# First expert started inside the tail of the state-space and router stage: earlier weight splits, another memory plan, the last routing steps between its products

### What is the reference?

```python
h = h + _L1_attn_ref(_layernorm(h), B_w, C_w, log_A, D_param)      # state-space scan
x = _layernorm(h)                                                  # (G=8 groups, S=552 tokens, M=256)
logits = einsum('GSM,ME->GSE', x, router_w)                        # 8 experts
dispatch, combine = _gating_top2(logits, C=140)                    # two choices, 140 slots per group and expert
expert_inputs = einsum('GSEC,GSM->EGCM', dispatch, x)
hidden = gelu(einsum('EGCM,EMH->EGCH', expert_inputs, w0)) * einsum('EGCM,EMH->EGCH', expert_inputs, w1)   # H=1368
out = einsum('EGCM,GSEC->GSM', einsum('EGCH,EHM->EGCM', hidden, wo), combine)
h = h + out
```

### What was edited?

The row buffers of `h` and `rows` stay in place longer, and the expert's buffers are laid around them with gaps: `whi` and nine of eleven `wlo` pieces no longer overlap what the stage still uses. Nine up-weight pieces are split in steps 2 to 4. The pipeline ends after step 15; its remaining work is written out. Some of it runs between the last step and the first expert, and the rest (the last logits, the choices and slots of groups 5 to 7, the last two pieces of `wlo`) between the first expert's eleven up-product steps, through X and O banks of PSUM. The first rows are loaded as soon as groups 0 to 2 are scattered and eleven chunks of `h` are stored. In the first expert the next chunk's rows are transposed before the third down tile, not before the first. The next expert's up-weights are loaded before its down-weights' wait. GpSimd's scatter order is unchanged.

```diff
-        whi = sbuf(ctx, "whi", [P, 2 * KD, H], F32R)
-        wlo = sbuf(ctx, "wlo", [P, 2 * KD, H], F32R)
+        H_EARLY = 11
+        WL_EARLY = 9
+        mhi, mlo, wohi, gap0, wolo, gap1, wlo_late, gap2, whi, wlo[0:9], row_buffers(0), gl, hm, ys, gap3, ...
 @block.sync
-            load_expert(sp, 0)
-            with sp.Fori(0, NCH) as c:  # store h, then
-            sp.wait_ge(s["h_out"], 16 * NCH)
-            sp.wait_ge(s["rt"], G * RT_ALL)
-            for j in range(NJ):
-                sp.wait_ge(scattered[j], 16 * 2 * TPG * min(GPC, G - GPC * j))
-                load_rows(sp, 0, j)
+            load_up(sp, 0)
+            load_down(sp, 0)
+            with sp.Fori(0, H_EARLY) as c:
+                sp.wait_ge(s["res_added"], c + (2 * NCH + 1))
+                sp.dma_start(out_tiles[:, bass.ds(c * TPC, TPC), :], tiles(h, c)).then_inc(s["h_out_a"], 16)
+            sp.wait_ge(scattered[0], 16 * 2 * TPG * GPC)
+            load_rows(sp, 0, 0)
+            for c in range(H_EARLY, NCH):
+                sp.wait_ge(s["res_added"], c + (2 * NCH + 1))
+                sp.dma_start(out_tiles[:, c * TPC:(c + 1) * TPC, :], tiles(h, c)).then_inc(s["h_out_b"], 16)
+            sp.wait_ge(scattered[1], 16 * 2 * TPG * GPC)
+            load_rows(sp, 0, 1)
+            sp.wait_ge(s["w_lo"], NH)
+            load_up(sp, 1)
+            sp.wait_ge(scattered[2], 16 * 2 * TPG * (G - 2 * GPC))
+            load_rows(sp, 0, 2)
+            sp.wait_ge(s["wo_lo"], NH)
+            load_down(sp, 1)
 @block.tensor
-            pipeline(ssm, END)
+            pipeline(ssm, NCH)
-            pe.wait_ge(s["rt"], G * RT_ALL)
-            gx_transpose(0, 0, True)
+            state_term(NCH - 1, 1)
+            pe.wait_ge(s["res_added"], R0 + NCH - 2)
+            gx_transpose(0, 0, True)
+            logits(NCH - 4, 0)
+            router_transpose(NCH - 3)
+            pe.wait_ge(s["gx_lo"], 1)
+            back_transpose(pe, R0 + NCH - 2, 3 * NCH - 1)
+            pe.wait_ge(s["lg_taken"], NCH - 3)
+            def late(i):          # after up-product step i of the first chunk
+                if i == 0:
+                    pe.wait_ge(s["res_added"], R0 + NCH - 1)
+                    back_transpose(pe, R0 + NCH - 1, 3 * NCH - 1)
+                    pe.wait_ge(s["rx_done"], NCH - 2)
+                elif i == 1:
+                    pe.wait_ge(s["res_added"], R0 + NCH)
+                    count_tokens(LAST - 2, late_before, late_counts)
+                    logits(NCH - 3, 1, late_logits)
+                    pe.wait_ge(s["res_sb"], R0 + NCH)
+                    router_transpose(NCH - 2, O)
+                elif i == 3:
+                    logits(NCH - 2, 0, late_logits)
+                    router_transpose(NCH - 1, O)
+                elif i == 5:
+                    logits(NCH - 1, 1, late_logits)
+                elif i == 6:
+                    pe.wait_ge(s["rt"], (LAST - 2) * RT_ALL + RT_TAKEN)
+                    count_tokens(LAST - 1, late_before, late_counts)
 ...
+                        if first and j == 0 and t == 1:
+                            pe.wait_ge(s["rt"], (LAST - 1) * RT_ALL + RT_TAKEN)
+                            count_tokens(LAST, late_before, late_counts)
+                        if first and t == 2:
+                            if j == 0:
+                                pe.wait_ge(s["rt"], LAST * RT_ALL + RT_TAKEN)
+                                pe.wait_ge(s["lg_taken"], NCH)
+                            next_rows()
 @block.vector (ssm step c; ScalarE has the same loop for whi)
+                if 2 <= c <= 4:
+                    for i in range(3 * c - 6, 3 * c - 3):
+                        split_w(0, i)
+            def late(i):
+                if i == 1:
+                    take_counts(LAST - 2, late_before, late_counts)
+                    place(LAST - 2)
+                elif i == 2:
+                    take_logits(NCH - 3, late_logits)
+                    less_max(LAST - 1)
+                    dve.wait_ge(s["so_ps"], NCH)
+                    split_w(0, WL_EARLY)
+                elif i == 3:
+                    split_w(0, WL_EARLY + 1)
+                    take_meta(0, 0)
+                elif i == 4:
+                    take_logits(NCH - 2, late_logits)
+                    choose(LAST - 1)
+                elif i == 6:
+                    take_logits(NCH - 1, late_logits)
+                elif i == 7:
+                    take_counts(LAST - 1, late_before, late_counts)
+                    place(LAST - 1)
+                elif i == 8:
+                    less_max(LAST)
+                elif i == 9:
+                    choose(LAST)
+                if i >= 5:
+                    for w in range(2 * i - 10, min(2 * i - 8, NH)):
+                        split_wo(0, w)
```

More of the change, by code:

```diff
@@ L220, in fusion_kernel, with row_buffers @@
         pre.close()
-        assert 4 * 4 * KD * H <= 4 * NTILE * D, "w0 and w1, split before the rows are dispatched, fit in the place of h"
-        whi = sbuf(ctx, "whi", [P, 2 * KD, H], F32R)
-        wlo = sbuf(ctx, "wlo", [P, 2 * KD, H], F32R)
[L226 to L232, removed]
+        H_EARLY = 11
+        WL_EARLY = 9
+        mhi = sbuf(ctx, "mhi", [P, NH, NC], F32R)
+        mlo = sbuf(ctx, "mlo", [P, NH, NC], F32R)
+        wohi = sbuf(ctx, "wohi", [P, NH, D], F32R)
+        gap0 = sbuf(ctx, "gap0", [P, 1232])
+        wolo = sbuf(ctx, "wolo", [P, NH, D], F32R)
+        gap1 = sbuf(ctx, "gap1", [P, 800])
+        wlo_late = [sbuf(ctx, f"wlo{i}", [P, 2 * KD, HT[i][1]], F32R) for i in range(WL_EARLY, NH)]
+        gap2 = sbuf(ctx, "gap2", [P, 5096])
+        whi = sbuf(ctx, "whi", [P, 2 * KD, H], F32R)
+        wlo = [sbuf(ctx, f"wlo{i}", [P, 2 * KD, HT[i][1]], F32R) for i in range(WL_EARLY)] + wlo_late
+        gr, gate, tix, gxhi, gxlo = ([None] * NJ for _ in range(5))
+        def row_buffers(j):
+            gr[j] = sbuf(ctx, f"gr{j}", [SMAX, ST, ROW])
+            gxhi[j] = sbuf(ctx, f"gxhi{j}", [P, KD, NC], F32R)
+            gxlo[j] = sbuf(ctx, f"gxlo{j}", [P, KD, NC], F32R)
+            gate[j] = sbuf(ctx, f"gate{j}", [SMAX, ST])
+            tix[j] = sbuf(ctx, f"tix{j}", [SMAX, ST], U32)
+        row_buffers(0)
         gl = [sbuf(ctx, f"gl{i}", [P, NC]) for i in range(2)]
         hm = [sbuf(ctx, f"hm{i}", [P, NC]) for i in range(2)]
-        mhi = sbuf(ctx, "mhi", [P, NH, NC], F32R)
-        mlo = sbuf(ctx, "mlo", [P, NH, NC], F32R)
         ys = [sbuf(ctx, f"ys{i}", [SMAX, D]) for i in range(ST)]
+        gap3 = sbuf(ctx, "gap3", [P, 200])
+        row_buffers(1)
+        row_buffers(2)
         def psum(name):
@@ L346, in load_expert, with load_down @@
                              w[one].rearrange("e (k p) h -> (e p) k h", p=P)).then_inc(s["w_load"], 16)
+        def load_down(sp, e):
+            one = bass.ds(e, 1)
             full = NH - 1
@@ L802, in gx_transpose, with expert @@
                 i.then_inc(s["gx_ps"], 1)
-            pe.wait_ge(s["rt"], G * RT_ALL)
+            R0 = 2 * NCH
             pe.sem_inc(s["y_ps"], 1)
+            state_term(NCH - 1, 1)
+            pe.wait_ge(s["res_added"], R0 + NCH - 2)
             gx_transpose(0, 0, True)
-            def expert(e, last):
+            logits(NCH - 4, 0)
[22 more added lines that the diff above has]
+                    count_tokens(LAST - 1, late_before, late_counts)
+            def expert(e, last, first=False):
                 for j, (_, n) in enumerate(CHUNKS):
@@ L819, in expert, with next_rows @@
                                 ins = mm3(banks((S, R)[i % 2], n, hn)[:, w, :], whi[:, w * KD + k, h0:h0 + hn],
-                                          wlo[:, w * KD + k, h0:h0 + hn], gxhi[j][:, k, 0:n], gxlo[j][:, k, 0:n],
+                                          wlo[i][:, w * KD + k, :], gxhi[j][:, k, 0:n], gxlo[j][:, k, 0:n],
                                           k == 0, k == KD - 1)
                         ins.then_inc(s["up_ps"], 1)
[L823 to L826, removed]
-                    for t, (a0, a) in enumerate(slot_tiles(n)):
+                        if first and j == 0:
+                            late(i)
+                    def next_rows():
+                        if j < NJ - 1:
+                            gx_transpose(e, j + 1, False)
+                        elif not last:
+                            gx_transpose(e + 1, 0, False)
+                    if not first:
+                        next_rows()
+                    for t, (a0, a) in enumerate(slot_tiles(n)):
+                        if first and j == 0 and t == 0:
+                            pe.wait_ge(s["rx_done"], NCH)
+                        if first and j == 0 and t == 1:
[5 more added lines that the diff above has]
+                                pe.wait_ge(s["lg_taken"], NCH)
+                            next_rows()
                         pe.wait_ge(s["y_sb"], q * ST + (ST, ST - 1, ST + 1)[t])
@@ L840, in expert @@
                         ins.then_inc(s["y_ps"], 1)
```

(169 more changed lines are left out.)

79 lines of the change are left out of this document (38 added, 41 removed).

### What did one profiled run look like?

The page is one execution under the profiler, slowest core; times in us unless marked ns, Lnnn a source line. Parts: engine busy times, 40 slices in busy tenths (PEclk is TensorE's granted clock), DMA queues, the critical chain, the costliest instruction groups (busy, mean ns, idle before and its releaser), DMA issues.

```text
span 1443.5 us, 27896 instructions
## 1 busy us (share of the span) xinstructions
PE 1354.8 (94%) x9670; PEld 1326.6 (92%) x9670; DVE 800.6 (55%) x2047; ACT 706.2 (49%) x1575; POOL 429.6 (30%) x406
## 2 busy tenths in 40 slices
PE   8999998999967877599999999999999999999997
PEld 8999997999966876599999999999999999999997
DVE  5688886677657777634435435435435435435432
ACT  5555555788846654334434435434434434434432
POOL 1467764111100567851111111111211211121111
PEclk9999998999987676799999999999999999999999
DMA  8950003000001223252141041140141320320100
GB/s 279 258 109 0 0 0 118 1 0 0 1 9 33 57 69 81 70 148 56 12 147 22 8 149 22 12 139 12 39 120 13 88 75 4 114 49 7 11 10 10
DMA packets 89384, 84.79 MB, mean 59 GB/s; under 512 B 39876, under 2 KB 80256, under 8 KB 89072
## 3 DMA queue, kind: packets, MB, share of 16 engines
q1 hardware_dynamic: 44496, 70.08, 15.4%
q0 software_dynamic: 44544, 13.22, 6.3%
q10 hardware_dynamic: 288, 0.79, 0.2%
HBM read 56.84 MB, written 32.56 MB: 62 GB/s over the span
## 4 chain that ended last, share of the span: by engine, by line
PE 58%; DVE 1%; DMA 0%; issue 0%; POOLq 0%; ACT 0%; SPq 0%; DVEq 0%; ACTq 0%
PE S L526 7%; PE S L528 7%; PE S L527 7%; PE O L837 7%; PE O L838 6%; PE O L839 6%; PE R L528 6%; PE R L526 6%; PE R L527 6%; PE X L800 1%; DMA gr<-xrows 0%; POOLq L91 0%; PE S L739 0%; DVE wlo L1276 0%; DVE gxlo L1360 0%
## 5 line engine op out<-in xcount | busy, mean ns | idle before, releaser
L1495 POOL DMA_INDIRECT out_h<-ys,tix x72 | 151.9, 2110 | 655.7 <-ACT ys L1057 415.3
L1381 DVE TENSOR_TENSOR hm<-gl,S 128x374 f32<-128x374 f32 (+1 forms) x144 | 78.3, 544 | 360.9 <-ACT gl L1036 360.9
L837 PE MATMUL O<-wohi,mhi 128*124 128x256 f32 (+3 forms) x792 | 224.6, 284 | 0.0
L838 PE MATMUL O<-wolo,mhi 128*124 128x256 f32 (+3 forms) x792 | 222.4, 281 | 0.0
L839 PE MATMUL O<-wohi,mlo 128*124 128x256 f32 (+3 forms) x792 | 222.2, 281 | 0.0
L526 PE MATMUL S<-gxhi,whi 128*128 128x374 f32 (+3 forms) x576 | 192.7, 334 | 2.5 <-DVE gxlo L1360 2.0
L528 PE MATMUL S<-gxhi,wlo 128*128 128x374 f32 (+3 forms) x576 | 192.3, 334 | 0.0
L527 PE MATMUL S<-gxlo,whi 128*128 128x374 f32 (+3 forms) x576 | 192.0, 333 | 0.0
L528 PE MATMUL R<-gxhi,wlo 128*128 128x374 f32 (+1 forms) x480 | 159.9, 333 | 0.0
L526 PE MATMUL R<-gxhi,whi 128*128 128x374 f32 (+1 forms) x480 | 159.6, 333 | 0.0
L527 PE MATMUL R<-gxlo,whi 128*128 128x374 f32 (+1 forms) x480 | 159.5, 332 | 0.0
(11 more groups left out here) (236 smaller groups left out, 3306.4 us busy)
## 6 DMA issues: line engine op xcount, KB each, us to landing
wst<-in_w SPq DMA_DIRECT2D x16, 1368.0 KB, 8.9
wost<-in_wo SPq DMA_DIRECT2D x8, 1280.0 KB
xrows<-wst SPq DMA_DIRECT2D x1, 9275.0 KB, 47.9
pst<-in_patches SPq DMA_DIRECT2D x7, 864.0 KB, 5.6
out_h<-h SPq DMA_DIRECT2D x16, 276.0 KB
gr<-xrows SPq DMA_DIRECT2D x16, 258.8 KB
gr<-xrows SPq DMA_DIRECT2D x24, 128.4 KB
gr<-xrows SPq DMA_DIRECT2D x8, 256.7 KB
```

Source lines behind the costliest of these rows:

```text
L837: nc.tensor.matmul(o, lh, wohi[0:hn, i, :], start=i == 0, stop=False)
L838: nc.tensor.matmul(o, lh, wolo[0:hn, i, :], start=False, stop=False)
L1381: nc.vector.tensor_tensor(hm[i % 2][0:hn, 0:n], gl[i % 2][0:hn, 0:n], banks((S, R)[i % 2], n, hn)[:, 1, :], ALU.mult).then_inc(s["hm_done" ...
L1495: pool.indirect_dma_start(out=out, out_offset=bass.IndirectOffsetOnAxis(tix[j][0:a, t:t + 1], 0), in_=ys[t][0:a, :], in_offset=None, bound ...
```

### What were the times without the change?

| | us |
|---|---|
| median of 3 runs (lowest, highest) | 1445.07 (1440.98, 1445.68) |
| profiled execution | 1445.35 |
| its span | 1443.5 |
| PE / DVE / ACT / POOL busy in the span | 1354.8 / 800.6 / 706.2 / 429.6 |

### Faster or slower?

The edit saved 0.64% of the run time.

The changed kernel takes 1435.76 us (median of 13 runs, 1429.67 to 1440.06), against 1445.07 us before (13 runs, 1440.98 to 1451.22): 0.9936 of before, 95% interval 0.9924 to 0.9947. That is 9.3 us faster, less than half of the 21 us forecast, and the time lies above the range's upper end, 1435, by 0.8 us.

What follows compares the result with a forecast made beforehand. Bounds: TensorE's wait for first rows, then GpSimd's scatter chain. 563 + 3 + 32, two down phases and one up phase give 641, scatters 642; third-chunk up-products at 646 instead of 667 save 21 us: 1424 us, range 1415 to 1435.

Steps and rivals of the forecast that it cites:

- The start: First expert's up-products on TensorE: claimed to start at about 563 us instead of 596, before a 3 us charge.
- the 3: Nine of eleven weight splits moved into stages 2 to 4 on VectorE: charged 3 us to all that follows.
- the step that failed: First expert's first chunk: leftover routing, some 15 us of VectorE work, makes the up phase about 32 us rather than 25.
- the term of 7 us: First up phase of the first expert: about 32 us rather than 25, because of the leftover routing.
- the sum: Up to the third chunk: 563 + 3 + 32, two down phases and one up phase; up-products at about 646, not 667.
- The rival that fell: Copy experiment's rival, ScalarE's table loads in the first chunk: low-part down-weights wait goes, 5 to 7 us gained; no chance given.
- The scatters: Third chunk's rows: in place at about 642 us, from 630.6 + 3 us delay + about 8 for landing and load.

### Why the direction was right and the size was wrong

**Main cause.** The kernel is 9.3 us faster because the first expert's up-products start 31.6 us earlier in the trace, counted from the first state-space scan; it is not 21 us faster because the first chunk of rows then takes 58.2 us instead of 37.4. The routing put between its products makes the difference: with all routing finished before the first product, and with it the old order of transposes and down-weight splits inside the first expert, the first chunk took 37.7 us and the kernel 1439.17 us. The memory plan, the early weight splits and the early loads were kept in that run.

**The start, right.** The forecast had the products starting 33 us earlier less 3 us for the early weight splits, so 30; measured were 31.6 us with the splits in it. The splits cost 2.9 us between the first and the ninth scan of the changed kernel's trace, and 3.5 to 5.5 us in the traces of five variants with the same program up to there, so the 3 is at the low end. The row load that TensorE had waited 8.67 us for was no longer waited for.

**The first chunk, the step that failed.** The forecast took the leftover routing for some 15 us of VectorE work, let it lengthen the first up phase by 7 us (25 to 32), with the rest hidden behind TensorE, and left the down phase at 12. Measured were 38.4 us for the up phase (558.00 to 596.35) and 19.9 for the down phase: the term of 7 us was 20.8 us. Both halves of it were off. VectorE did 22.2 us more work in this chunk, not 15, and the chunk grew by nearly as much, not by half of it: TensorE was idle for 8.0 us more and busy for 12.8 us more, at a mean clock of 0.85 against 0.95 and with its own part of the leftover work.

A sum of busy times does not show this, because what counts is the order in the queues. On VectorE each choice is a chain of 14 dependent instructions, 3.3 us in one piece, and the next multiplication and the low part of the down-weights stand behind it. Leaving out the choices of the last two groups took away a wait of 3.1 us and shortened the chunk by 5.8 us (kernel 1432.79 us). On ScalarE the first gelu stands behind the normalization of the leftover chunks, which in turn waits for VectorE; it starts 6.8 us after its products end (561.84 to 568.67), and TensorE waits 2.6 us before the third up-product step. No run took that wait away by itself. Leaving out 2.9 us of TensorE's own leftover work shortened the chunk by nothing (kernel 1436.39 us); the time came back as waits for VectorE.

**The clock, missing from the sum.** After the 2.6 us wait ahead of the third up-product step TensorE ran at a granted clock of 0.50, and after the 3.1 us wait in the first down tile at 0.50 again, the lower of its two levels (1.2 GHz of 2.4). Filling the two waits with unread matmuls kept it at 1.00 behind them and shortened the chunk by 3.9 us, to 1432.02 us in all. The Trainium skill, in "TensorE: Matmul & The Clock Gate", section "What's actually happening", says that the throttled state is the default and that activity releases it; the trace agrees, with 1.00 behind the filled waits.

**The rival that fell.** ScalarE loads activation tables around the two late exponentials, 1.28 us each: one before each exponential and one before the gelu after it. Replacing the exponentials by copies, which takes these four loads away, shortened the chunk by only 1.4 us (kernel 1433.49 us). A fifth load, ahead of the first gelu, stayed in that run, so its share of the 2.6 us wait is not known. The Trainium skill, in "ScalarE: Activation LUTs", section "What ACT_TABLE_LOAD costs", gives about 1283 ns for a load and a further 1380 ns of drain for a switch of tables; the trace agrees on the load, 1.28 us, and shows no such drain, since the exponential starts 1.29 us after its load does (577.69 to 578.98).

**The scatters, a bound that was placed too early.** The forecast had the third chunk's rows in place at about 642 us on the clock of the trace before, and let them set the third chunk's start. In the changed kernel they do not bind: the first chunk is so long that no wait for them shows. But the bound is later than forecast. Without the two choices TensorE did wait for these rows and transposed them 238.4 us after the first scan, which is 648.7 us on that clock; with the choices and the late logits left out and the waits filled it waited 3.6 us, to 239.0 (kernel 1434.51 us). From the end of the last scatter to the transposes the two runs took 12.7 and 12.9 us, where the forecast had 8; the load alone took 10.8 and 10.6 us from its issue instead of the 6 us read from the earlier load. And the scatters ended 4.7 us later than before in the changed kernel's trace, not 3. With rows that late, the saving at the third chunk's start was about 14 us (257.2 - 243.0), so 21 us was out of reach even with a short first chunk. That the down-weights' load, issued 1.3 us behind, slows the row load is likely but was not tried.

**What the sum should have been.** In the two traces: start 31.6 us earlier, first chunk 20.8 us longer, the rest 0.9 us longer: 9.9 us, against 9.3 timed. Agreement that close is partly luck, since traces of the same program differ by up to 3 us ahead of the first expert.

**What stays open.** The choices and the clock do not add up to all of the 20.8 us: with the choices and the late logits left out and the waits filled the chunk still took 50.5 us, 0.85 of them because rows were then late. The leftover normalizations with the late first gelu, the slots and counts, and the weight splits on VectorE and ScalarE were not taken away one by one.

### What carries over to other kernels?

When work is moved into the shadow of a busy engine, read the shadow from the engine that feeds it: work queued behind a chain of dependent small instructions waits for all of it, here 3.3 us at a time, and the sum of busy times does not show that. Follow a wait back more than one step: the engine that ends it may itself have waited for another, as VectorE did for ScalarE's first gelu. Check what is left of the gain against the next bound (here the last scatter plus a load that took 10.8 us instead of 6) before forecasting the full head start. Short waits on TensorE can cost twice, once as idle time and again at half clock; keeping the clock up through two waits was worth 3.9 us here.

### What did the runs show of the hardware that was not expected?

After a wait of 3.1 us the 256-column down-product matmuls went from one every 0.12 us to one every 0.21 us, and the windows from 602 to 610 us show a granted clock of 0.58 and 0.57; with matmuls in the wait that nobody reads the corresponding stretch ran at 1.00. Unneeded work on TensorE made the kernel faster (1432.02 us against 1435.76). And a row load of about 390 KB that TensorE waited for took 10.8 and 10.6 us from issue to first use when a weight load of 1280 KB was issued 1.3 us after it, and 8.8 us with another weight load 0.9 us after it, against 6 us for the first chunk's load in the kernel before. That the weight loads are the cause was not tried.
